# Setup adds in six steps, shared terms copied by GpSimd, two weight-side buffers in place of three

## The edit

The adds of the setup are divided into six steps, behind the fields of the blocks P, Q, S, p, q and s. Shared terms of the rectangles and of the lone field, so far small adds of VectorE, become copies of GpSimd; the own terms, so far copies of GpSimd, become adds of VectorE. The single fields and block B are appended to the rows of `d` (54 words per pair before, 112 after), so ScalarE takes the 40 singles in one copy, and `w` has two buffers instead of three. The next unit's `d` load also waits for the singles, and ScalarE's and GpSimd's unit work waits for `d` alone.

```diff
+D_B = len(ROW_D)
+ROW_D += block("B")
+D_SINGLES = len(ROW_D)
+ROW_D += block("p")[3:] + block("P") + block("Q") + block("p")[:3] + block("s")[3:] + block("S") + block("q") + block("s")[:4]
-    PRODS, WS, DS = 2, 3, 3
+    PRODS, WS, DS = 2, 2, 3
...
             def with_second_block(letter):
                 for column, slot, w, x, x0, x1, y, g0, g1 in RECTANGLES:
-                    if y == letter:
-                        f, g, n = block(x)[x0:x1], block(y)[g0:g1], g1 - g0
-                        done = own_term((x1 - x0, n, len(block(y))),
-                                        lambda a, b, c: z_at(column, w, slot + a * n + b, block(y)[c]),
-                                        lambda a, b, c: y_at(block(y)[c], f[a], g[b]))
+                    if x != letter:
+                        continue
+                    f, g, n = block(x)[x0:x1], block(y), g1 - g0
+                    for m in range(len(g) - g0):
+                        done = own_term((x1 - x0, min(g1, len(g) - m) - g0),
+                                        lambda a, b: z_at(column, w, slot + a * n + b, g[g0 + b + m]),
+                                        lambda a, b: y_at(f[a], g[g0 + b], g[g0 + b + m]))
                 return done
...
-            pool.wait_ge(emptied, Y_BANKS_OF["S"])
-            for letter in "PQS":
-                within_block(letter)
-            for letter in "PQS":
-                done = with_second_block(letter)
-            done.then_inc(z_copied, 1)
-            for letter in "pqs":
+            for letter in "PQSpqs":
                 pool.wait_ge(emptied, Y_BANKS_OF[letter])
                 within_block(letter)
-                with_lone(letter)
+                if letter == "S":
+                    with_lone()      # the 23 shared terms of field 20, as copies
                 with_second_block(letter).then_inc(z_copied, 1)
             for u in range(UNITS):
                 pool.wait_ge(d_loaded[u % DS], 16 * (u // DS + 1))
-                pool.wait_ge(w_loaded[u % WS], 16 * (u // WS + 1))
...
         def _(sp):
             for u in range(UNITS):
                 if u >= WS:
                     sp.wait_ge(filled, filled_through_unit(u - WS))
...
                 if u < DS:
                     sp.wait_ge(filled, Y_BANKS)
+                    sp.wait_ge(c1_ready, 1)
                 else:
                     sp.wait_ge(prod_ready, u - DS + 1)
                     sp.wait_ge(rest_ready, u - DS + 1)
+                    sp.wait_ge(singles_ready, u - DS + 1)
...
+            dve.wait_ge(emptied, Y_BANKS_OF["P"])
+            mixed_of_triangles("P", "B")
+            mixed_of_triangles("P", "Q").then_inc(z_begun, 1)
+            dve.wait_ge(emptied, Y_BANKS_OF["Q"])
+            mixed_of_rectangles(("PQ",))
...
+            own_of_second_block("PQ")
             dve.wait_ge(emptied, Y_BANKS_OF["S"])
-            mixed_of_rectangles(SEVENS)
...
-            shared_of_rectangles(SEVENS)
+            mixed_of_rectangles(("QS", "SP"))
...
+            own_of_second_block("QS")
...
             dve.wait_ge(emptied, Y_BANKS_OF["s"])
             own_of_rectangles(SEVENS, "s")
-            sevens("s", own=True)
+            own_of_sevens("s")
             own_of_triangles("q", "s")
+            own_of_lone("s")
             mixed_of_rectangles(("qs", "sp"))
...
-            dve.wait_ge(z_copied, 4)
-            shared_of_lone(["ps", "qs", "ss"])
-            shared_of_rectangles(("qs", "sp")).then_inc(z_ready, 1)
+            dve.wait_ge(z_copied, 5)
+            own_of_second_block("qs")
+            dve.wait_ge(z_copied, 6)
+            own_of_second_block("sp").then_inc(z_ready, 1)
...
             def singles(u):
-                act.wait_ge(w_loaded[u % WS], 16 * (u // WS + 1))
-                for column in range(4):
-                    done = nc.scalar.copy(
-                        view(prod0 + u % PRODS * UNIT * PROD + column * LISTED, (PROD, UNIT), (1, SINGLES)),
-                        view(w_0 + u % WS * UNIT * W_WORDS + SINGLES_AT[column], (W_WORDS, UNIT), (1, SINGLES)))
-                done.then_inc(singles_ready, 1)
+                act.wait_ge(d_loaded[u % DS], 16 * (u // DS + 1))
+                nc.scalar.copy(view(prod0 + u % PRODS * UNIT * PROD, (PROD, UNIT), (LISTED, 4), (1, SINGLES)),
+                               view(d_0 + u % DS * UNIT * D_WORDS + D_SINGLES, (D_WORDS, UNIT), (SINGLES, 4), (1, SINGLES)))\
+                    .then_inc(singles_ready, 1)
+            act.wait_ge(z_ready, 1)
             for u in range(PRODS):
                 singles(u)
```

More of the change, by code:

```diff
@@ L46 @@
 ROW_D = [f for name in "PQS" for f in block(name) + block(name)[:3]] + [f for name in "pqs" for f in block(name) + block(name)[:2]]
+D_B = len(ROW_D)
+ROW_D += block("B")
+D_SINGLES = len(ROW_D)
+ROW_D += block("p")[3:] + block("P") + block("Q") + block("p")[:3] + block("s")[3:] + block("S") + block("q") + block("s")[:4]
 WINDOW_AT = [44, 51, 58, 0, 6, 12]
 D_AT = {"P": 0, "Q": 10, "S": 20, "p": 30, "q": 38, "s": 46}
-W_B, D_LONE = 58, 26
+D_LONE = 26
 TRIANGLES = [(0, 10, 0, "P"), (1, 10, 1, "Q"), (2, 10, 2, "S"), (0, 49, 3, "p"), (3, 10, 4, "q"), (3, 58, 5, "s")]
@@ L60 @@
 PARTS = [[(0, 0, 49), (3, 49, 115)], [(1, 0, 115)], [(2, 0, 115)], [(4, 0, 58), (5, 58, 115)]]
-SINGLES_AT = [41, 51, 73, 64]
 def run_slot(n, m):
@@ L151, in cin_kernel @@
         w0_0, w0_second0 = d_0, w_0
-        c1_second0 = w_0 + Y_WIDTH
-        assert w0_0 + Y_WIDTH <= out_sb0 and c1_second0 + SINGLES * HID <= d_0
+        c1_second0 = d_0 + Y_WIDTH
+        assert w0_second0 + Y_WIDTH <= d_0 and c1_second0 + SINGLES * HID <= out_sb0
         banks = [ctx.enter_context(nc.psum_tensor(f"stage{i}", [P, BANK], F32)) for i in range(6)]
@@ L183, in cin_kernel @@
         Y_BANKS = FIELDS * len(Y_PARTS)
-        Y_BANKS_OF = {x: (block(x)[-1] + 1) * len(Y_PARTS) for x in "Spqs"}
+        Y_BANKS_OF = {x: (block(x)[-1] + 1) * len(Y_PARTS) for x in "PQSpqs"}
         TURNS = [(k, min(FOUR, PAIRED - k)) for k in range(0, PAIRED, FOUR)]
@@ L240, in with_second_block @@
                 for column, slot, w, x, x0, x1, y, g0, g1 in RECTANGLES:
-                    if y == letter:
-                        f, g, n = block(x)[x0:x1], block(y)[g0:g1], g1 - g0
-                        done = own_term((x1 - x0, n, len(block(y))),
-                                        lambda a, b, c: z_at(column, w, slot + a * n + b, block(y)[c]),
-                                        lambda a, b, c: y_at(block(y)[c], f[a], g[b]))
-                return done
-            def with_lone(letter):
-                i = block(letter)
+                    if x != letter:
+                        continue
@@ L250, in with_lone @@
+                    f, g, n = block(x)[x0:x1], block(y), g1 - g0
[3 more added lines that the diff above has]
+                                        lambda a, b: y_at(f[a], g[g0 + b], g[g0 + b + m]))
+                return done
+            def with_lone():
                 for column, slot, w, b0, b1 in LONE_LISTS:
-                    own_term((b1 - b0, len(i)), lambda b, c: z_at(column, w, slot + b, i[c]),
-                             lambda b, c: y_at(i[c], 21 + b0 + b, LONE))
@@ L254, in _ @@
-            pool.wait_ge(emptied, Y_BANKS_OF["S"])
-            for letter in "PQS":
-                within_block(letter)
-            for letter in "PQS":
-                done = with_second_block(letter)
-            done.then_inc(z_copied, 1)
-            for letter in "pqs":
+                    for x, y in ("pp", "pq", "ps", "qq", "qs", "ss"):
+                        f = [b for b in block(x) if b0 <= b - 21 < b1]
+                        if not f:
+                            continue
+                        at, i = slot + f[0] - 21 - b0, block(y)
+                        if x != y:
+                            own_term((len(f), len(i)), lambda j, c: z_at(column, w, at + j, i[c]),
+                                     lambda j, c: y_at(LONE, f[j], i[c]))
+                            continue
+                        for m in range(i[-1] - f[0] + 1):
+                            own_term((min(len(f), i[-1] - f[0] + 1 - m),), lambda j: z_at(column, w, at + j, f[j] + m),
+                                     lambda j: y_at(LONE, f[j], f[j] + m))
@@ L273, in _ @@
                 d, to = d_0 + u % DS * UNIT * D_WORDS, prod0 + u % PRODS * UNIT * PROD
-                b = w_0 + u % WS * UNIT * W_WORDS + W_B
                 for column, slot, w, x in TRIANGLES:
@@ L282, in _ @@
                     done = nc.gpsimd.tensor_tensor(view(to + column * LISTED + slot, (PROD, UNIT), (1, b1 - b0)),
-                                                   view(b + b0, (W_WORDS, UNIT), (1, b1 - b0)),
+                                                   view(d + D_B + b0, (D_WORDS, UNIT), (1, b1 - b0)),
                                                    view(d + D_LONE, (D_WORDS, UNIT), (0, b1 - b0)), ALU.mult)
@@ L296, in _ @@
             sp.wait_ge(w0_ready, 1)
```

(68 more changed lines are left out.)

## The computation

```python
def reference(x, W0, W1):          # x (512, 39, 64), W0 (39, 39, 128), W1 (39, 128, 128)
    x0, h, outs = x, x, []
    for W in (W0, W1):
        h = jnp.einsum('bid,bjd,ijh->bhd', x0, h, W)
        outs.append(h)
    return jnp.concatenate(outs, axis=1).sum(axis=-1)
```

## Baseline

| | |
|---|---|
| time, median of 2 runs | 345.41 us (345.37 to 345.44) |
| profiled execution, its own time | 348.13 us |
| its span, first to last instruction | 346.3 us |
| granted TensorE clock, mean | 0.906 |
| PE busy | 266.4 us (77%) |
| DVE busy | 206.2 us (60%) |
| ACT busy | 137.9 us (40%) |
| POOL busy | 93.1 us (27%) |
| setup adds of DVE (line 318) | 252 adds, 52.4 us |
| setup copies of POOL (line 229) | 54 copies, 16.1 us |
| single fields' copies of ACT (line 516) | 128 copies, 24.4 us |

### One profiled run, no edit

How to read it: one execution, slowest core, us unless ns; L and a number is a source line. 1 busy time by engine, 2 the same in 40 slices (tenths; PEclk the granted TensorE clock), 3 DMA queues, 4 the chain that set the end, 5 groups by cost and what they waited for, 6 DMA issues and landing times.

```text
span 346.3 us, 16242 instructions
## 1 busy us (share of the span) xinstructions
PE 266.4 (77%) x7325; PEld 229.5 (66%) x7325; DVE 206.2 (60%) x734; ACT 137.9 (40%) x366; POOL 93.1 (27%) x221
## 2 busy tenths in 40 slices
PE   2999999000694666669889789889979889889997
PEld 1555554000694555558878789778878778779996
DVE  1100799999944678976766677667757766630000
ACT  1677777000396444543335333443345334422000
POOL 9400752200402236653222322223224222300000
PEclk9999999755599556969999989999999999999999
DMA  7610000500002233423322332224223322200000
GB/s 267 272 43 0 3 1 1 162 1 0 0 2 70 75 85 127 142 73 103 110 72 74 85 125 89 73 74 131 81 74 109 117 75 74 72 4 19 0 2 15
DMA packets 10869, 25.10 MB, mean 72 GB/s; under 512 B 1200, under 2 KB 5808, under 8 KB 10672
## 3 DMA queue, kind: packets, MB, share of 16 engines
q1 hardware_dynamic: 10224, 23.54, 21.6%
q10 hardware_dynamic: 576, 0.52, 0.4%
HBM read 23.54 MB, written 0.52 MB: 69 GB/s over the span
## 4 chain that ended last, share of the span: by engine, by line
PE 74%; issue 20%; ACT 3%; DMA 1%; SPq 0%
PE out_ps L603 32%; PE stage L583 25%; PE stage L553 15%; ACT arena L501 3%; PE stage L561 2%; DMA arena<-in_w 1%; ACT arena L516 0%; ACT arena L527 0%; SPq L290 0%; SPq L289 0%; ACT arena L508 0%
## 5 line engine op out<-in xcount | busy, mean ns | idle before, releaser
L583 PE MATMUL stage<-arena 64*32 64x115 f32 (+4 forms) x6144 | 90.0, 248 | 37.2 <-issue 33.8
L603 PE MATMUL out_ps<-arena 128*128 128x128 f32 x920 | 111.9, 282 | 3.8 <-issue 3.8
L603 PEld LDWEIGHTS out_ps<-arena 128*128 128x128 f32 x920 | 107.3, 196 | 8.3 <-issue 8.0
L527 ACT COPY arena<-stage 128x460 f32<-128x460 f32 x128 | 63.2, 545 | 120.1 <-PE stage L583 119.0
L583 PEld LDWEIGHTS stage<-arena 64*32 64x32 f32 x6144 | 77.5, 112 | 46.7 <-issue 43.7
L419 DVE TENSOR_TENSOR arena<-arena 128x224 f32<-128x224 f32 (+1 forms) x192 | 63.4, 395 | 65.4 <-PE stage L583 65.3
L422 DVE TENSOR_TENSOR arena<-arena 128x392 f32<-128x392 f32 (+5 forms) x288 | 90.7, 382 | 0.0
L278 POOL TENSOR_TENSOR arena<-arena 128x24 f32<-128x24 f32 x96 | 42.9, 473 | 175.2 <-PE stage L583 146.2
L318 DVE TENSOR_TENSOR arena<-arena 128x18 f32<-128x18 f32 (+32 forms) x252 | 52.4, 289 | 20.1 <-ACT arena L497 20.0
L553 PE MATMUL stage<-arena 128*128 128x390 f32 x156 | 53.1, 503 | 6.7 <-DMA arena<-in_w 6.7
L553 PEld LDWEIGHTS stage<-arena 128*128 128x128 f32 x156 | 30.3, 195 | 28.9 <-DVE arena L429 6.7
(11 more groups left out here) (7 smaller groups left out, 2.2 us busy)
## 6 DMA issues: line engine op xcount, KB each, us to landing
arena<-in_x_w SPq DMA_DIRECT2D x32, 360.0 KB, 3.1
arena<-in_x_d SPq DMA_DIRECT2D x32, 216.0 KB, 3.6
arena<-in_w SPq DMA_DIRECT2D x1, 1344.0 KB, 9.7
arena<-in_c SPq DMA_DIRECT2D x2, 640.0 KB, 11.3
arena<-in_w SPq DMA_DIRECT2D x2, 390.0 KB, 3.7
arena<-in_w SPq DMA_DIRECT2D x1, 768.0 KB, 6.9
out<-arena ACTq DMA_DIRECT2D x4, 128.0 KB, 1.7
arena<-in_w SPq DMA_DIRECT2D x1, 384.0 KB, 4.9
```

Of the source, the lines that this page charges most:

```text
L527: nc.scalar.copy(view(s0[n % 2] + s * PAIRS + t, (B, LISTED), (1, FOUR)), banks[2 * q % RING + s][:, 0:LISTED * FOUR].rearrange("p (n b) - ...
L583: done = nc.tensor.matmul(banks[2 * q % RING + s][WIDE * column:WIDE * (column + 1), 0:LISTED * FOUR] .rearrange("p (n b) -> p b n", b=FOU ...
L603: done = nc.tensor.matmul(to, view(s0[n % 2] + k * B, (1, B)), weights, start=k == 0, stop=k == LISTED - 1, skip_group_check=True)
```

## Timing with the edit

The edit cost 4.7% of the run time.

The changed kernel takes 361.0 us (median of 11 runs) against 345.9 (10 runs of the kernel before): a ratio of 1.047, 95% interval 1.042 to 1.053. It is slower by 15 us. The profiled execution took 361.4 us and has a span of 359.6 us, 13.3 longer than before.

The account below looks back on a forecast made before the run. Two stretches were to decide: TensorE's setup wait for VectorE's adds, and the units' wait for the d load. 345.4 - 16.2 (setup) - 0.7 (one copy) + 4 (first batch) + 2 (later batches) = 334.5 us, between 329 and 342.

Parts of the forecast that it names:

- Where the gain lies: Setup: TensorE idles from 59.8 us to 89.48 behind VectorE's adds; the time gained there is all on the path.
- How large the gain is: Setup: the weights stand at about 73.2 us instead of 89.4, 16.2 us gained.
- the last 21 small adds: Setup, VectorE's last step: its 21 small shared adds take near 4 us and leave the step.
- VectorE's last step: Setup, the adds that must stay behind the last field: about 15 us in the trace, 12 after the change.
- The step before it: Setup, VectorE's adds ahead of the last step: 0.8 us allowed for a backlog.
- The one copy of the single fields in place of four: Ahead of the first sums: one copy of singles instead of four saves another 0.7 us.
- That the d load would newly start only when unit u-2 is summed: Unit cycle: d is issued behind the waiting w load; products start an estimated 5 us after that event, so far 0.08.
- What that wait costs: First batch: two units cost about 13.3 us instead of 12.1, 4 us lost.
- Later units: Later batches, which also weigh: sums follow the event by about 11 us against 5 + 4.85 needed; 2 us allowed.
- The strongest way to lose: Larger d loads land 7.5 us behind the event, later unit pairs wait 1.5 us each: about 357 us; slower overall 0.06.

## Looking back

### Why the prediction was wrong

334.5 us was forecast, between 329 and 342, and 361.0 measured. The main cause of the slowdown is the order of two DMA issues: with two buffers for the weights' side (`w`) instead of three, the `w` load of unit u waits until unit u-2 is summed, and the load of `d`, from which the products are made, is issued behind it on the same queue, so the products of unit u start 4.8 us after that moment, where they had started 0.1 after it. Two buffers alone, put into the kernel before, made it 361.6 us against 347.5; issuing d ahead of w in the changed kernel took it from 361.0 to 341.3 (from 1.047 to 0.980 of the kernel before). Against the forecast, the traces of one execution each put 10.4 us of the miss on units 2 to 9, 8.7 on the later units and 6.0 on the setup.

- **Where the gain lies: right.** TensorE stood idle in the setup for VectorE's adds, and a shorter setup goes through to the end: the new setup alone took 335.1 us against 347.5.
- **How large the gain is: 16.2 us were expected for the weights, 10.2 came** (11.5 with the setup alone). The forecast dropped the last 21 small adds from VectorE's last step at 4 us; in the trace of before they take 2.0, about 0.1 each, so dropping them frees half. The last step took 14.5 us, not 12. The step before it ended 3 us behind its data, not 0.8, and the products of the weights came 1.3 us later in this execution. The one copy of the single fields in place of four was to save 0.7 us ahead of the first sums; it saved 0.5 (1.10 us for the first two units against 1.59).
- **That the d load would newly start only when unit u-2 is summed: right, and its length too.** From that moment to the start of the products 5 us were estimated, and 4.0 to 5.8 (mean 4.82) were measured.
- **What that wait costs: the step that failed.** The forecast took 13.3 us for two units in the first batch (eight units) instead of 12.1, and 4 us lost in all. In the traces a unit of units 2 to 9 is summed 14.7 us after the one two before it, on average (11.5 before), and 14.4 us are lost over these units, 11.8 of them in units 2 to 7 of the first batch. Of the 13.3, load 5 + products 4.85 left 3.4 for the sums and hand-overs, and that term was too small: load and products were met (4.8 and 4.8), but a unit's sums took 4.9 from first to last, and had taken 5.2 before. In both kernels they hold pauses for which no semaphore stands (0.9 to 2.7 us each in the changed one; 13.6 us over these units before, 11.8 after). The new wait came on top of them: TensorE's waits for a unit's products grew from 1.4 to 17.9 us.
- **Later units: 2 us allowed, 10.7 lost.** In the later batches TensorE also weighs; sums were taken to begin about 11 us after unit u-2 is summed, load and products needed 9.85 by the estimate, and a margin of 1 us was taken as enough. But 11 was near a mean: in units 10 to 31 of the kernel before, sums began 10.5 us after it on average and single units 9.0 us. Now products ended 8.8 to 10.5 us after it, and units 13, 20, 24 and 28, which had begun their sums after 9.0, 10.2, 9.2 and 9.2 us, each started 0.21 us behind their products. Those four took 8.81, 9.40, 8.72 and 8.42 us where before they took 6.74, 6.97, 6.63 and 6.54: 8.5 of the 10.7 us. Of the 10.7, 7.5 lie in pauses inside the sums of units 10 to 31 (15.9 us before, 23.4 after).
- **The strongest way to lose was named, every later pair of units waiting behind d, but by the wrong condition**: it asked for loads 7.5 us behind the end of unit u-2, and 4.8 was enough. That its 357 us comes near the 361.0 is luck: the first batch lost more than the later ones, and of those four units lost most.

The pair of timelines of unit 20 shows how a later unit loses. First the kernel before, then the changed one: weighing (lines 603, 607), then sums (583, 587).

```profile
234.51 2.50 PE L603 MATMUL out_ps<-arena 128*128 128x128 f32 x20 [0.71 <-issue]
236.94 2.74 PE L583 MATMUL stage<-arena 64*32 64x49 f32 x192
239.60 3.39 PE L603 MATMUL out_ps<-arena 128*128 128x128 f32 x28
```

```profile
239.62 2.50 PE L607 MATMUL out_ps<-arena 128*128 128x128 f32 x20 [0.71 <-issue]
242.06 1.38 PE L587 MATMUL stage<-arena 64*32 64x49 f32 x107
245.96 1.25 PE L587 MATMUL stage<-arena 64*32 64x66 f32 x85 [2.52 <-issue]
```

The same 192 matmuls run in one piece before. After, they start right behind their products (these end at 241.85) and break after 107 for 2.5 us. Why the break is longer then is not shown.

What stays open: the larger d row costs 6 to 9 us even when it is issued early (343.9 us against 335.0 with the small one on one chip), and no run separates its bytes from the work of ScalarE and GpSimd that now reads it. That the pauses are code loading is read from traces only, as told below.

### What to carry to other kernels

When loads share an issuing queue, a buffer taken from the first delays the second as well: follow every issue behind the shortened wait, not only the load whose buffers were cut. A load that used to be ready when its consumer was released is worth its whole latency once it starts at that same release; putting the issue that can go early ahead of the one that must wait cost nothing here and gave 20 us. Where an engine has pauses of its own, a new wait can come on top of them, so they belong in the sum of the cycle. A margin of 1 us taken from a mean of 11 us is none where single units have less.

### What the runs showed of the hardware

TensorE's pauses follow its place in the program: in all seven traces those over 0.25 us inside a unit's sums stand ahead of the same 27 of the 6144 matmuls or of part of these 27, as ahead of the last 77 of unit 24 and the last 43 of unit 25 here, first before, then changed.

```profile
265.34 1.18 PE L583 MATMUL stage<-arena 64*32 64x115 f32 x77 [0.43 <-issue]
...
272.90 0.76 PE L583 MATMUL stage<-arena 64*32 64x58 f32 x43 [1.21 <-issue]
```

```profile
276.07 1.18 PE L587 MATMUL stage<-arena 64*32 64x115 f32 x77 [2.12 <-issue]
...
283.91 0.75 PE L587 MATMUL stage<-arena 64*32 64x58 f32 x43 [1.48 <-issue]
```

In the first batch TensorE stops after about 128 matmuls with as many weight loads, 256 instructions. The page counts 57 packets with 0.93 MB in the instruction queue, 16 KB each, in the kernel before and in the changed one:

```profile
q8 instruction: 57, 0.93, 1.1%
```

In every trace such a packet starts about 2.4 us (the median) before TensorE goes on after a pause, and from the first sums on they come every 3.9 us in the kernel before and every 4.4 in the changed one. In four of the changed kernel's five longest waits for products none starts: there is one at 101.1 us and the next at 108.2, and TensorE stood from 104.2 to 107.05. In the fifth, from 119.3 to 122.0, one starts at 119.9, half a microsecond after TensorE stopped. So a wait for data seems to hold back the next load of code too, but this rests on few cases. No run changed the number of TensorE's instructions, so that the pauses are loads of code is a reading and not a test. The page of the Trainium skill "Runtime: NRT & Kernel Launch", under its instruction fetch mechanics, says that code is refilled in 16 KiB blocks of 256 instructions and that crossing a block is mostly hidden. The block agrees with the packets here; hidden it is not, with 33.3 us of such pauses inside sums in the kernel before and 38.8 in the changed one.
